# A gated attention block and a mixture of experts on one core: a new order on four engines, twelve adds moved to VectorE, turned tokens kept in DRAM

## The chip, the cores and the metric

One core of a Trainium2 chip (trn2) runs the kernel. The metric is the device time of one execution in microseconds, lower is better. Engines are named as in the profile: PE is TensorE (PEld its weight loads), DVE is VectorE, ACT is ScalarE, POOL is GpSimd, SP is SyncE, which issues most of the DMAs here.

## The reference

The input x is 4 batches of 512 tokens with 512 features. Two layers are added to it, each with a gate:

```python
def smooth_quant_linear(x, w):            # x [T, D], w [O, D]
    s = sqrt(max(colmax|x|, EPS) / max(colmax|w|, EPS))
    xs, ws = x / s, w * s
    x_scale, w_scale = rowmax|xs| / 127, rowmax|ws| / 127
    x_q, w_q = round(xs / x_scale), round(ws / w_scale)
    return x_q @ w_q.T * x_scale * w_scale.T

# each batch: layer "a" is fside (512 x 512), layer "b" is ctx (512 x 256)
h = smooth_quant_linear(layernorm(x), fside)
gate, up = split(h)
x = x + tanh(g_xattn) * smooth_quant_linear(silu(gate) * up, ctx)

# all 2048 tokens: 16 experts, the best two of each token, plus a shared expert
hidden = layernorm(x)
routed = sum over the best two e: weight_e * (silu(h @ w_gate[e]) * (h @ w_up[e])) @ w_down[e]   # I = 352
shared = (silu(h @ ws_gate) * (h @ ws_up)) @ ws_down                                             # IS = 704
x = x + tanh(g_ffn) * (routed + shared)
```

Every expert takes up to 256 tokens.

## The kernel before, in words

The function `flamingo_block` writes one program for each engine by hand, with semaphores between them. Tokens of a batch lie as 4 tiles of 128 rows.

*Stages.* The four batches go through layer a and layer b one after the other. What a batch needs on PE, ACT, DVE and POOL stands in one list of calls for each engine (POOL L576 to L625, ACT L921 to L1106, DVE L1718 to L1969, PE L2433 to L2717), and each engine works its list strictly in order. A call's name tells its step: `stats_a`, `norm_a`, `normalise_a` are the first normalisation, `amax_*`, `peaks_*`, `ratio_*`, `root_*`, `smooth_*` and `row_s` make the smoothing factors, `scale_x` and `scale_w` (L548, on POOL) apply them, `x_steps` and `w_steps` (L1395, L1347) make the steps, `quant_*` and `ints_*` round, `turn_*` transposes on PE, `product_a`/`product_b` (L2286) multiply, `dequant_a`/`dequant_b` (L1489) scale back. `add_x` (L570 to L573, on POOL) then adds the second layer's output y to x for batches 1 to 3, tile by tile, and `stats_b`, `norm_b`, `normalise_b`, `turn_y`, `x_hi`, `x_lo` make the normalised and turned tokens of the mixture of experts. Batch 0 has functions of its own (`first_*`; `first_add_x`, L1562, is already on DVE).

*Precision.* Mixture matmuls split each operand in a high and a low part of float32r and do three matmuls (`three`, L2137 to L2139). ACT makes the high part, DVE or POOL the low one (`split_gu_lo` L562, `split_d_lo` L568 on POOL; `tokens` L1716, `weights_gu` L1693 on DVE).

*Filler.* The shared expert for batches 0 to 2, six halves of 256 tokens, is done as soon as their turned tokens are there: `shared_up` and `shared_down` stand between the layer steps in PE's list and fill its time. Their ACT and DVE parts are `shared_silu`, `shared_hi`, `shared_hid` (L1665), `shared_lo` (L1673) and `sum_shared` (L1682). Before there is such work, `keep_busy(n)` (L2193 to L2196) issues n matmuls of 128x512 without any use; 45 of them in nine places (12, 2, 3, 4, 6, 1, 1, 1, 15).

*Routing.* The batches' logits are ranked (`top_two`, `count`, `positions`, `add_table`, `index` on DVE, `rank`, `table` on PE); the normalised tokens are in a DRAM scratch (`x2n_scratch`), from where POOL gathers 256 rows for each expert by indirect DMA (`gather`, L627 to L634). `turn_tokens` (L2420 to L2431) transposes them on PE, `tokens` splits them on ACT (L915 to L918) and DVE (L1711 to L1716).

*Experts and the tail.* A loop of 16 experts follows, then the shared expert for batch 3 (`TAIL`, two halves, each with two items `tail_up`/`tail_down`, so experts E to E+3 by number). For these halves SP reloads the normalised tokens from the scratch (`load_tokens`, L425 to L428), and they are turned and split once more, although batch 3's tokens were already turned in the first part. Meanwhile POOL gathers the experts' outputs for the combination by 32 indirect DMAs (`gather_rows`, L654 to L671), and DVE adds them up (`add_low` L2084, `add_high` L2091, `shared_rows`, `last_rows`).

The adds on POOL as they stand before:

```python
            def add_x(b, j):
                emptied_b(pool, unit_b(b, B_Y + j))
                pool.tensor_tensor(x2[:, b, j], x2[:, b, j], y[:, j], ALU.add).then_inc(x_added, 1)
```

Of the kernel before, what the change touches and what calls it, by code (L numbers as in the profile page):

```python
# [24 lines left out]
def flamingo_block(nc, x, guw, dw, g_x, g_f, gate_w, w_gate, w_up, w_down, s_gate, s_up, s_down, out):  # L25
# [29 lines left out]
    x2n_dram = nc.dram_tensor("x2n_scratch", (B * T, D), F32).ap()  # L55
    eo_dram = nc.dram_tensor("expert_out_scratch", (E * CAP, D), F32).ap()
# [168 lines left out]
    def unit_a(b, u):  # L225

        return A_UNITS * b + u
# [9 lines left out]
    with ExitStack() as ctx:  # L237
# [99 lines left out]
        def _(sp):  # L337
# [71 lines left out]
            load_d(0, w_down[0])  # L409
            sp.wait_ge(sh_gu, CHUNKS)  # L410
# [29 lines left out]
            load_shared(E, 0)  # L440
            load_tokens(0)
            store_eo(E - 3, 1)
# [18 lines left out]
        def _(pool):  # L461
# [82 lines left out]
            def scale_w(a):  # L544

                emptied_a(pool, unit_a(a, A_S))
                for j in range(J):
                    last = pool.tensor_tensor(w1[:, j, :], w1[:, j, :], line_a[:], ALU.mult)  # L548
                last.then_inc(scaled_w[LA], 1)

            def scale_w2(b):

                pool.wait_ge(row_s_b_done, b + 1)
                for j in range(0, J, 2):
                    last = pool.tensor_tensor(w2[:, j:j + 2, :], w2[:, j:j + 2, :], line_b[:, 0:I2].unsqueeze(1).broadcast_to((P, 2, I2)),
                                              ALU.mult)
                last.then_inc(scaled_w[LB], 1)
# [21 lines left out]
            first_scale_w(1)  # L579
            norm_a(1)  # L580
            root_b(0)
            scale_w2(0)
            split_d_lo(0)
            split_d_lo(1)
            split_d_lo(2)
            norm_a(2)
            split_gu_lo(0)
            split_gu_lo(1)
            split_gu_lo(2)
            first_norm_b(0)  # L590
            root_a(1)
            scale_w(1)
            split_gu_lo(3)
            split_gu_lo(4)
            split_d_lo(3)
            split_d_lo(4)
            first_norm_b(1)
            split_d_lo(5)
# [3 lines left out]
            scale_w2(1)  # L602
            scale_w(2)
            add_x(1, 0)
            add_x(1, 1)
            norm_a(3)
            add_x(1, 2)
            add_x(1, 3)
            norm_b(1)
            root_b(2)  # L610
            scale_w2(2)
            root_a(3)
            scale_w(3)
            add_x(2, 0)
            add_x(2, 1)
            add_x(2, 2)
            add_x(2, 3)
            norm_b(2)
            root_b(3)
            scale_w2(3)  # L620
            add_x(3, 0)
            add_x(3, 1)
            add_x(3, 2)
            add_x(3, 3)
# [11 lines left out]
            pool.wait_ge(x2n_out, 16 * B)  # L636
# [55 lines left out]
        def _(act):  # L692
# [20 lines left out]
            def normalise_a(a):  # L713

                act.wait_ge(rstd_a_done, 4 * a)
                act.wait_ge(x1_in if a == 1 else x_in, 16)
                act.wait_ge(gated_done, a)
                for j in range(J):
                    last = act.activation(xn[:, j, :], x2[:, a, j, :], ACT.Identity, bias=shift_a[:, a, j:j + 1],
                                          scale=rstd_a[:, a, j:j + 1])  # L720
                last.then_inc(xn_done, 1)

            def quantise(src, inv, done):

                for j in range(J):
                    last = act.activation(src[:, j, :], src[:, j, :], ACT.Copy, bias=MAGIC + LOW16, scale=inv[:, j:j + 1])
                last.then_inc(done, 1)
# [42 lines left out]
            def quant_x(a):  # L770

                act.wait_ge(x_steps_done[LA], a + 1)
                quantise(xn, small[LA]["x_inv"], qx_done[LA])
# [20 lines left out]
            def quant_w(a):  # L794

                act.wait_ge(w_steps_done[LA], a + 1)
                quantise(w1, small[LA]["w_inv"], qw_done[LA])
# [28 lines left out]
            def quant_g(b):  # L826

                act.wait_ge(x_steps_done[LB], b + 1)
                quantise(gated, small[LB]["x_inv"], qx_done[LB])
# [14 lines left out]
            def quant_w2(b):  # L844

                act.wait_ge(w_steps_done[LB], b + 1)
                quantise(w2, small[LB]["w_inv"], qw_done[LB])
# [7 lines left out]
            def normalise_b(b):  # L855

                act.wait_ge(rstd_b_done, 4 * b)
                for j in range(J):
                    last = act.activation(y[:, j, :], x2[:, b, j, :], ACT.Identity, bias=shift_b[:, j:j + 1],  # L859
                                          scale=rstd_b[:, j:j + 1])  # L860
                last.then_inc(x2n_done, 1)
# [42 lines left out]
            def weights_d(e, q):  # L904
# [4 lines left out]
                if isinstance(e, int) and e == 0:  # L909
                    emptied_b(act, unit_b(B - 1, B_LGT))  # L910
# [11 lines left out]
            router()  # L922
            copy_s(0)
            split_gu_hi(0)
            split_gu_hi(1)
# [4 lines left out]
            copy_w(0)  # L930
            ints_w(0, 0)
            split_gu_hi(2)
            split_gu_hi(3)
            split_d_hi(0)
            tanh()
            first_silu(0)
            first_silu(1)
            abs_w(1)
            normalise_a(1)
            copy_sb(0)  # L940
            split_d_hi(1)
            split_d_hi(2)
            split_d_hi(3)
# [1906 lines left out]
```

## Time and profile before

| what | value |
|---|---|
| median of three runs | 575.45 us (572.97 to 578.16) |
| profiled execution, its own time | 573.87 us |
| its span, first to last instruction | 571.9 us |
| mean granted clock of PE, 1.0 is 2.4 GHz | 0.951 |
| busy: PE, DVE, ACT, POOL | 518.2, 422.5, 317.0, 170.9 us |

Times in rows are microseconds from the span's start. A row of the timeline has the start, the duration, the engine, the line and the operation, out<-in with their shapes; in brackets the idle time before it and what ended it. Matmuls are pipelined, so a row's duration is longer than the step to the next row. A window row has its length, then for each engine the busy time and number of instructions (PE, PEld, DVE, ACT, POOL), then PE's mean granted clock, the DMAs' share and their GB/s.

### The profile page before, as it was taken

The numbers are of one execution on the slowest core, as the hardware profiler recorded it, in microseconds if no ns is written. First come the engines' busy times: TensorE is split into PE (matmuls) and PEld (weight loads), VectorE is DVE, ScalarE is ACT, GpSimd is POOL, SyncE is SP. The second block draws the span as 40 slices with busy tenths as digits, with TensorE's granted clock in tenths as the row PEclk, the third lists the DMA queues.
The fourth block names the chain that finished last, engine by engine and source line by source line (L and its number), as shares of the span: only waits on it lengthen the run. The fifth ranks groups of instructions, "written<-read, shape, count | busy, mean of one in ns | idle before, by whom it ended". The sixth has DMA issues, their size and how long they took to land.

```text
span 571.9 us, 9799 instructions
## 1 busy us (share of the span) xinstructions
PE 518.2 (91%) x3569; PEld 450.8 (79%) x3569; DVE 422.5 (74%) x860; ACT 317.0 (55%) x555; POOL 170.9 (30%) x189
## 2 busy tenths in 40 slices
PE   5573789999999999999899999999999999997695
PEld 2343487887898879888799999999999999986594
DVE  5889998998799695658557666666666666685487
ACT  1376176588548835352446766666666666762121
POOL 3418691373037102402222211111112200277420
PEclk9685798999999999999999999999999999999599
DMA  7950104011301130031667667777777776686345
GB/s 252 318 221 3 36 1 148 1 38 49 100 2 38 74 103 1 1 124 36 211 207 225 226 228 229 246 255 233 262 240 240 254 247 221 220 263 191 109 148 220
DMA packets 45473, 88.96 MB, mean 156 GB/s; under 512 B 4272, under 2 KB 24752, under 8 KB 44160
## 3 DMA queue, kind: packets, MB, share of 16 engines
q1 hardware_dynamic: 40320, 71.74, 37.1%
q0 software_dynamic: 5120, 16.78, 9.2%
q8 instruction: 21, 0.34, 0.3%
q14 instruction: 12, 0.10, 0.1%
HBM read 71.73 MB, written 16.78 MB: 155 GB/s over the span
## 4 chain that ended last, share of the span: by engine, by line
PE 51%; DVE 28%; ACT 7%; issue 6%; POOL 5%; another core or an unknown queue 3%; DVEq 0%; ACTq 0%; POOLq 0%
PE ps_gu L2137 9%; PE ps_gu L2138 8%; PE ps_gu L2139 8%; PE ps_d L2137 5%; PE ps_d L2138 4%; PE ps_d L2139 4%; PE ps_a L2430 2%; POOL x L573 2%; PE ps_d L2166 1%; ACT y L859 1%; DVE x L2091 1%; PE ps_a L2286 1%; PE ps_gu L2744 1%; DVE w_lo L1693 1%
## 5 line engine op out<-in xcount | busy, mean ns | idle before, releaser
L2137 PE MATMUL ps_gu<-ex_xhi,w_hi 128*128 128x256 f32 x320 | 92.6, 289 | 6.5 <-issue 3.5
L2139 PE MATMUL ps_gu<-ex_xhi,w_lo 128*128 128x256 f32 x320 | 91.9, 287 | 3.1 <-issue 3.1
L2138 PE MATMUL ps_gu<-ex_xlo,w_hi 128*128 128x256 f32 x320 | 92.1, 288 | 0.0
L2137 PE MATMUL ps_gu<-xt_hi,sw_hi 128*128 128x256 f32 x264 | 78.0, 296 | 1.8 <-DVE sh_hid L1665 1.7
L2138 PE MATMUL ps_gu<-xt_lo,sw_hi 128*128 128x256 f32 x264 | 75.6, 286 | 0.0
L2139 PE MATMUL ps_gu<-xt_hi,sw_lo 128*128 128x256 f32 x264 | 75.5, 286 | 0.0
L2137 PEld LDWEIGHTS ps_gu<-ex_xhi,w_hi 128*128 128x128 f32 x320 | 62.7, 196 | 11.9 <-issue 7.5
L2138 PEld LDWEIGHTS ps_gu<-ex_xlo,w_hi 128*128 128x128 f32 x320 | 63.0, 197 | 1.5
L2139 PEld LDWEIGHTS ps_gu<-ex_xhi,w_lo 128*128 128x128 f32 x320 | 62.9, 197 | 0.9 <-issue 0.9
L1122 ACT ACTIVATE ex_hhi<-ex_hid 128x256 fp32r<-128x256 f32 (+1 forms) x60 | 25.0, 417 | 58.7 <-DVE ex_hid L1989 57.2
L2137 PEld LDWEIGHTS ps_gu<-xt_hi,sw_hi 128*128 128x128 f32 x264 | 51.4, 195 | 4.5 <-DVE sh_hid L1665 2.7
L2137 PE MATMUL ps_d<-wd_hi,ex_hhi 128*128 128x512 f32 (+1 forms) x120 | 49.9, 416 | 4.7 <-DVE ex_hlo L1991 3.9
L629 POOL COPY idx_col<-idx 128x2 uint32 (+1 forms) x16 | 5.5, 341 | 160.6 <-PE ps_a L2430 134.5
L2138 PEld LDWEIGHTS ps_gu<-xt_lo,sw_hi 128*128 128x128 f32 x264 | 51.5, 195 | 0.8
L2139 PEld LDWEIGHTS ps_gu<-xt_hi,sw_lo 128*128 128x128 f32 x264 | 51.4, 195 | 0.0
L670 POOL DMA_INDIRECT got<-expert_out_scratch,slot_col x32 | 34.0, 1064 | 55.3 <-DMA expert_out_scratch<-eo 37.9
L1991 DVE TENSOR_TENSOR ex_hlo<-ex_hid,ex_hhi 128x256 fp32r<-128x256 f32 (+1 forms) x60 | 25.4, 424 | 30.9 <-ACT ex_hhi L1122 28.5
L2138 PE MATMUL ps_d<-wd_lo,ex_hhi 128*128 128x512 f32 (+1 forms) x120 | 47.9, 399 | 0.0
L2139 PE MATMUL ps_d<-wd_hi,ex_hlo 128*128 128x512 f32 (+1 forms) x120 | 47.6, 397 | 0.0
L1693 DVE TENSOR_TENSOR w_lo<-raw_gu,w_hi 128x1024 fp32r<-128x1024 f32 x36 | 43.9, 1219 | 0.0
L633 POOL DMA_INDIRECT xg<-x2n_scratch,idx_col x32 | 33.8, 1056 | 17.6 <-POOL idx_col L629 12.7
L899 ACT ACTIVATE w_hi<-raw_gu 128x2048 fp32r<-128x2048 f32 x18 | 34.2, 1902 | 0.2 <-DMA raw_gu<-in_L_ffn_w_up 0.2
(294 smaller groups left out, 1349.1 us busy)
## 6 DMA issues: line engine op xcount, KB each, us to landing
raw_gu<-in_L_ffn_w_gate SPq DMA_DIRECT2D x16, 704.0 KB
raw_gu<-in_L_ffn_w_up SPq DMA_DIRECT2D x16, 704.0 KB
raw_d<-in_L_ffn_w_down SPq DMA_DIRECT2D x16, 512.0 KB
expert_out_scratch<-eo SPq DMA_DIRECT2D x16, 512.0 KB, 7.2
w<-in_fside_BxS2xS SPq DMA_DIRECT2D x4, 1024.0 KB, 6.6
x2n_scratch<-y SPq DMA_DIRECT2D x4, 1024.0 KB, 4.4
raw_d<-in_L_ffn_w_down SPq DMA_DIRECT2D x16, 192.0 KB
out<-x SPq DMA_DIRECT2D x3, 1024.0 KB, 3.9
```

The source lines that it names most:

```text
L573: pool.tensor_tensor(x2[:, b, j], x2[:, b, j], y[:, j], ALU.add).then_inc(x_added, 1)
L633: pool.indirect_dma_start(xg[q][:, h, :], None, x2n_dram, bass.IndirectOffsetOnAxis(idx_col[:, q, h:h + 1], 0)).then_inc(xg_in[q], 16)
L670: pool.indirect_dma_start(got[HOME[b, n]][:, j, :], None, rows, bass.IndirectOffsetOnAxis(slot_col[:, b, j, n:n + 1], 0)).then_inc(got_in[ ...
L859: last = act.activation(y[:, j, :], x2[:, b, j, :], ACT.Identity, bias=shift_b[:, j:j + 1], scale=rstd_b[:, j:j + 1])
L899: act.activation(w_hi[q][:], raw_gu[q][:, :, :, 0:OWN], ACT.Copy)
L1122: act.activation(ex_hhi[0:k, part, :], ex_hid[0:k, (q + m) % 2, :], ACT.Copy).then_inc(ex_hi, 1)
L1693: dve.tensor_tensor(w_lo[q][:, g], raw_gu[q][:, g, :, 0:OWN], w_hi[q][:, g].bitcast(F32), ALU.subtract)
L1991: dve.tensor_tensor(ex_hlo[0:k, part, :], ex_hid[0:k, (q + m) % 2, :], ex_hhi[0:k, part, :].bitcast(F32), ALU.subtract).then_inc(ex_lo, 1)
L2137: pe.matmul(dst, a_hi, b_hi, start=start, stop=False)
L2138: pe.matmul(dst, a_hi, b_lo, start=False, stop=False)
L2139: return pe.matmul(dst, a_lo, b_hi, start=False, stop=stop)
L2430: last = pe.transpose(ps_xt[:, c, h * P:(h + 1) * P], xg[q][:, h, c * P:(c + 1) * P], ident[:])
```

## The change

- **Lists.** The four lists of calls are in a new order. `scale_w`, `scale_w2`, `normalise_a`, `normalise_b`, `quantise` (with `quant_x`, `quant_w`, `quant_g`, `quant_w2`), `stats_a` and `stats_b` are called in two halves of two tiles; their instructions are the same.
- **Adds.** `add_x` (12 instructions of 128x512) goes from POOL to DVE, after the dequantisations of its tiles.
- **Filler.** `keep_busy` has 134 matmuls in 16 places (12, 3, 11, 28, 3, 3, 6, 13, 4, 18, 2, 1, 5, 17, 2, 6).
- **Turned parts.** After the last `x_hi`/`x_lo`, SP stores batch 3's turned high and low parts in a DRAM scratch (two stores of 1 MB). In the tail, `load_tokens` loads them back, two loads of 512 KB for a half, straight into where the tail's matmuls read. The two `turn_tokens` and four `tokens` of the tail are gone. The waits on `x2n_out` count the two stores too: POOL's first gather, DVE's `weights_gu(0)`, and, newly, ACT's `weights_d(0)`.
- **First expert.** `turn_tokens(0, 0, 0)` stands five `shared_down` calls earlier on PE, `tokens(0, 0)` before the last `sum_shared` on DVE, `weights_d(0, 0)` earlier on ACT and DVE.
- **Tail.** DVE's `hidden` is cut into `hidden_product` and `hidden_low` with `add_low`/`add_high` pieces between them; the last item's `tail_up(2)` goes before its `tail_down(0)`.

```diff
+            for u in (C - 2, C - 1):
+                emptied_b(sp, unit_b(B - 1, B_X2T + u))
+            for part, turned_rows in enumerate((xt_hi, xt_lo)):
+                sp.dma_start(xt_v[part], turned_rows[(B - 1) % 2][:].bitcast(F32)).then_inc(x2n_out, 16)
...
-                sp.wait_ge(ex_xt, E - 1 + t)
-                sp.dma_start(xg[t % 2][:], x2n_v[b][:, HALF * h:HALF * (h + 1), :]).then_inc(xf_in[t % 2], 16)
+                sp.wait_ge(ex_gu, M * (E - 1 + t))
+                sp.dma_start(ex_xhi[t % 2][:].bitcast(F32), xt_v[0][:, h]).then_inc(xf_in[t % 2], 16)
+                sp.dma_start(ex_xlo[t % 2][:].bitcast(F32), xt_v[1][:, h]).then_inc(xf_in[t % 2], 16)
...
-            def add_x(b, j):
-
-                emptied_b(pool, unit_b(b, B_Y + j))
-                pool.tensor_tensor(x2[:, b, j], x2[:, b, j], y[:, j], ALU.add).then_inc(x_added, 1)
...
+            def add_x(b, j):
+
+                emptied_b(dve, unit_b(b, B_Y + j))
+                dve.tensor_tensor(x2[:, b, j], x2[:, b, j], y[:, j], ALU.add).then_inc(x_added, 1)
...
             norm_a(1)
             root_b(0)
-            scale_w2(0)
-            split_d_lo(0)
+            scale_w2(0, 0)
+            scale_w2(0, 1)
             split_d_lo(1)
+            split_gu_lo(2)
+            root_a(1)
+            first_norm_b(0)
+            scale_w(1, 0)
             split_d_lo(2)
+            scale_w(1, 1)
+            split_gu_lo(3)
...
-            pool.wait_ge(x2n_out, 16 * B)
+            pool.wait_ge(x2n_out, 16 * B + 32)
...
                 if isinstance(e, int) and e == 0:
+                    act.wait_ge(x2n_out, 16 * B + 32)
                     emptied_b(act, unit_b(B - 1, B_LGT))
...
-            keep_busy(15)
+            keep_busy(17)
+            row_rs(1)
+            row_s(1)
+            keep_busy(2)
             turn_y(0, 0)
             turn_y(0, 1)
-            row_rs(1)
-            row_s(1)
+            keep_busy(6)
             shared_up(0, 0, 0, 0)
...
             shared_down(2, 1, 3, 0)
+            turn_tokens(0, 0, 0)
             shared_down(2, 1, 3, 1)
             shared_down(2, 1, 4, 0)
             shared_down(2, 1, 4, 1)
             shared_down(2, 1, 5, 0)
             shared_down(2, 1, 5, 1)
-            turn_tokens(0, 0, 0)
...
-                    pe.wait_ge(ex_x, E + t + 1)
+                    pe.wait_ge(xf_in[t % 2], 32 * (t // 2 + 1))
...
-                    if w and t + 1 < len(TAIL):
-                        turn_tokens(E + t + 1, E // 2, (t + 1) % 2)
```

## Rows read from the trace of the kernel before

**Rows 1.** The page: busy times of the engines, and the chain that ended last

```profile
PE 518.2 (91%) x3569; PEld 450.8 (79%) x3569; DVE 422.5 (74%) x860; ACT 317.0 (55%) x555; POOL 170.9 (30%) x189
...
PE 51%; DVE 28%; ACT 7%; issue 6%; POOL 5%; another core or an unknown queue 3%; DVEq 0%; ACTq 0%; POOLq 0%
```

**Rows 2.** Windows of the span (PE, PEld, DVE, ACT, POOL, clock, DMA)

```profile
20.00:40.00 20.00, 14.17 (x75) 7.36 (x73) 18.16 (x34) 12.71 (x18) 6.57 (x8) 0.71 0.65 234
40.00:60.00 20.00, 9.50 (x52) 6.10 (x53) 18.97 (x41) 11.85 (x17) 14.38 (x12) 0.66 0.19 71
60.00:80.00 20.00, 16.75 (x108) 14.57 (x106) 17.75 (x26) 7.94 (x13) 15.63 (x11) 0.83 0.00 1
80.00:100.00 20.00, 17.16 (x113) 13.05 (x111) 18.01 (x37) 13.52 (x21) 7.51 (x7) 0.91 0.29 106
120.00:160.00 40.00, 38.85 (x289) 31.67 (x288) 34.45 (x81) 30.65 (x49) 10.25 (x13) 1.00 0.20 67
...
280.00:300.00 20.00, 17.07 (x118) 15.94 (x117) 12.04 (x19) 10.10 (x17) 5.10 (x6) 0.91 0.67 213
...
520.00:540.00 20.00, 11.59 (x63) 9.89 (x61) 5.83 (x11) 3.64 (x8) 11.04 (x12) 0.75 0.60 171
```

**Rows 3.** Timeline of VectorE, 25 to 82 us

```profile
25.30 1.10 DVE L1347 SCALAR_TENSOR_TENSOR x_step_a<-x_max_a,consts 128x2 f32<-128x2 f32 x1
...
27.75 0.16 DVE L1347 SCALAR_TENSOR_TENSOR w_step_a<-w_max_a,consts 128x2 f32<-128x2 f32 x1
...
40.22 0.69 DVE L1540 TENSOR_TENSOR gated<-gated,xn 128x512 f32<-128x512 f32 x1 [0.16 <-ACT gated L810]
...
43.12 1.22 DVE L1277 TENSOR_TENSOR abs_a<-abs_a 128x1024 f32<-128x1024 f32 x1
...
52.11 1.09 DVE L1347 SCALAR_TENSOR_TENSOR w_step_b<-w_max_b,consts 128x4 f32<-128x4 f32 x1
...
59.44 2.76 DVE L1562 TENSOR_TENSOR x<-x,y 128x1024 f32<-128x1024 f32 x1
...
78.29 2.37 DVE L1347 SCALAR_TENSOR_TENSOR w_step_a<-w_max_a,consts 128x4 f32<-128x4 f32 x1
```

**Rows 4.** Timeline of GpSimd, 56 to 76 us

```profile
56.47 7.94 POOL L562 TENSOR_TENSOR sw_lo<-raw_sgu,sw_hi 128x1024 fp32r<-128x1024 f32 x3
...
70.87 5.06 POOL L548 TENSOR_TENSOR w<-w,line_a 128x512 f32<-128x512 f32 x4 [4.03 <-ACT line_a L761]
```

**Rows 5.** Timeline of TensorE, 59 to 73 us

```profile
59.84 3.40 PE L2196 MATMUL ps_gu<-ident_b 128*128 128x512 bf16 x15
66.48 1.97 PE L2166 MATMUL ps_d<-ident,y 128*128 128x128 f32 x8 [3.25 <-DVE y L1239]
...
69.96 0.55 PE L2137 MATMUL ps_gu<-xt_hi,sw_hi 128*128 128x256 f32 x1
...
72.63 0.28 PE L2137 MATMUL ps_gu<-xt_hi,sw_hi 128*128 128x256 f32 x1
```

**Rows 6.** A window of 2 us at the start of the shared expert

```profile
70.00:72.00 2.00, 2.00 (x10) 2.00 (x10) 2.00 (x1) 1.80 (x3) 1.13 (x1) 0.50 0.05 12
```

**Rows 7.** Timeline of GpSimd, the adds of batch 3

```profile
229.86 5.24 POOL L573 TENSOR_TENSOR x<-x,y 128x512 f32<-128x512 f32 x4 [8.29 <-DVE y L1489]
```

**Rows 8.** Waits, 279 to 300 us: us in total, times, longest

```profile
PE ps_gu L2137 <- DVE ex_xlo L1716: 2.4, 1, 2.4
```

**Rows 9.** The page's DMA issues: KB each, us to landing

```profile
x2n_scratch<-y SPq DMA_DIRECT2D x4, 1024.0 KB, 4.4
```

**Rows 10.** Timeline of TensorE, the first turn of the tail

```profile
493.16 1.03 PE L2430 MATMUL ps_a<-ident,xg 128*128 128x128 f32 x8
493.95 0.36 PE L2137 MATMUL ps_gu<-ex_xhi,wa_hi 128*128 128x256 f32 x1
```

**Rows 11.** Timeline of TensorE, in the stall of the tail

```profile
529.22 0.38 PE L2137 MATMUL ps_gu<-ex_xhi,w_hi 128*128 128x256 f32 x1 [3.20 <-issue]
```

**Rows 12.** Timeline of GpSimd, the last of the first 28 gathers

```profile
533.45 0.95 POOL L670 DMA_INDIRECT got<-expert_out_scratch,slot_col  x1 [0.30 <-DMA got<-expert_out_scratch,slot_col]
```

More of the change, by code:

```diff
@@ L1839, in _ @@
             dequant_a(2, 3)
-            shared_hid(0, 1, 4)
+            token_parts(0)
             x_lo(1, 0)
             x_lo(1, 1)
-            shared_lo(0, 1, 3)
             gate_up(2)
@@ L1846, in _ @@
             x_lo(1, 3)
-            token_parts(0)
+            peaks_w2(2)
+            shared_lo(0, 1, 4)
             shared_hid(0, 1, 5)
-            shared_lo(0, 1, 4)
+            shared_hid(1, 0, 0)
+            shared_lo(0, 1, 5)
             peaks_w(3)
-            shared_hid(1, 0, 0)
             positions(0)
             slot_rows(0)
+            shared_lo(1, 0, 0)
+            sum_shared(0, 1)
             top_two(1)
+            shared_hid(1, 0, 1)
+            token_parts(1)
+            shared_hid(1, 0, 2)
@@ L1870, in _ @@
-            g_steps(2)
             amax_peaks_x(3)
             ratio_a(3)
+            smooth_b(2)
+            count(1)
+            shared_hid(1, 0, 3)
+            shared_lo(1, 0, 2)
+            shared_lo(1, 0, 3)
+            smooth_a(3)
+            scale_g(2)
+            g_steps(2)
+            shared_hid(1, 0, 4)
             w2_steps(2)
-            smooth_a(3)
-            shared_lo(1, 0, 2)
-            token_parts(1)
-            shared_hid(1, 0, 3)
+            shared_lo(1, 0, 4)
@@ L1890, in _ @@
-            shared_hid(1, 1, 0)
-            shared_lo(1, 0, 5)
+            add_x(2, 2)
+            add_x(2, 3)
+            shared_hid(1, 1, 1)
+            stats_b(2, 0)
+            stats_b(2, 1)
+            sum_shared(1, 0)
             shared_lo(1, 1, 0)
-            shared_hid(1, 1, 1)
+            shared_hid(1, 1, 2)
+            dequant_a(3, 0)
+            peaks_w2(3)
             x_lo(2, 0)
             x_lo(2, 1)
-            peaks_w2(3)
+            dequant_a(3, 1)
+            dequant_a(3, 2)
@@ L1965, in _, with hidden_product @@
             index()
+            sum_shared(2, 0)
+            shared_lo(2, 1, 1)
             shared_hid(2, 1, 3)
-            sum_shared(2, 0)
+            weights_gu(0, 0, 0)
             shared_lo(2, 1, 2)
-            weights_gu(0, 0, 0)
+            shared_hid(2, 1, 4)
+            weights_d(0, 0)
+            shared_lo(2, 1, 3)
             weights_gu(0, 0, 1)
-            shared_hid(2, 1, 4)
-            shared_lo(2, 1, 3)
+            shared_lo(2, 1, 4)
             shared_hid(2, 1, 5)
-            shared_lo(2, 1, 4)
             shared_lo(2, 1, 5)
+            tokens(0, 0)
             sum_shared(2, 1)
-            tokens(0, 0)
-            weights_d(0, 0)
-            def hidden(e, q, m):
+            def hidden_product(e, q, m):
                 part = part_at(e, m) if isinstance(e, int) else m
@@ L2435, in _ @@
             turn_w(0, 1)
+            keep_busy(3)
             turn_w(0, 2)
@@ L2792, in tail_down, with step @@
                 fill_d(w, t % 2, ROWS[part], part, m == 0 and w == 0, final, first_half_done if final and t == len(TAIL) - 1 else None)
-            def step(e, k, q, first=False, evicted=True):
+            def step(e, k, q, first=False, evicted=True, turned=True):
                 up(e, q, 0, first)
@@ L2799, in step @@
                 down(e, q, 0, evicted)
-                turn_tokens(e + 1, k + q, 1 - q)
+                if turned:
+                    turn_tokens(e + 1, k + q, 1 - q)
                 up(e, q, 2, first)
@@ L2809, in _ @@
                 step(2 * r + 2, r + 1, 0)
-            step(E - 1, E // 2 - 1, 1)
+            step(E - 1, E // 2 - 1, 1, turned=False)
             for t in range(len(TAIL)):
```

812 lines of the change are left out of this document (432 added, 380 removed).

## Prediction

> **What bounds the kernel now.** I read the page's busy times and chain of waits first, then windows of 20 us, then engine timelines where the windows show TensorE (PE) idle or at its lower clock. PE is busy 91% of the span and the chain runs over it for 51%, over VectorE (DVE) for 28% [rows 1]. The windows say where each holds [rows 2]. From 20 to 60 us PE works 14.2 and 9.5 of 20 us while VectorE is busy 18.2 and 19.0: there VectorE is the bound. From 60 to 100 both are nearly full, but PE still loses 3.2 and 2.8 us to idling, and the granted clock is 0.83 and 0.91. From 120 to 160 PE works 38.85 of 40 at clock 1.00: only PE's own work counts. In 520 to 540 PE is down to 11.6 of 20 at clock 0.75, a stall by itself. So what the change does to VectorE pays before 100 us, between 280 and 288, and in the tail; between 100 and 280 it can only cost.
>
> The base of the sum is the profiled execution, 573.87 us. The median of the three timed runs is 575.45, 1.6 above it, and I add that at the end. About 1% (5.7 us) is what a measurement here can tell from no change.
>
> **Part A, the head up to the first shared-expert matmul (69.96 us).** In rows 3 a VectorE operation with two operands in SBUF sometimes takes far longer than the same operation elsewhere: 1.10 and 1.09 us for a tiny step that costs 0.16, and 2.76 us for an add of 128x1024 whose size costs 1.22. GpSimd was at work each time (its 7.94 us block of three splits starts at 56.47 [rows 4]). That is 0.94 + 0.93 + 1.54 = 3.4 us in which VectorE stood held on the path. The new order puts GpSimd's splits elsewhere, and moves one reduction of 512 (about 0.69, priced by the add at 40.22 [rows 3]) behind the first dequantisations. Sum 4.1; I take −4. The bounds: −1.9 if the long add is still hit, −4.8 if a second operation of 0.69 leaves the path too. PE follows one for one, because it waits 3.25 us for VectorE's normalised rows just before [rows 5].
>
> **Part B, the clock at the start of the shared expert.** After that 3.25 us wait PE works at the half level (1.2 GHz): its first shared matmul takes 0.55 us, the one at 72.63 takes 0.28, and the window 70 to 72 has PE full at 0.50 [rows 5, 6]. From 69.96 to 72.63 half the speed loses 2.7 / 2 = 1.3. keep_busy goes from 45 to 134 matmuls without use, among them 17 + 2 + 6 between the last product and this point, where 15 stood. At full clock one costs 3.40/15 = 0.227 us [rows 5], so 28 take 6.4, 18 take 4.1, 17 take 3.9: about the gaps that they stand in. They are hidden by PE's own waiting. I take −1.3; bounds −1.3 and 0. What they cost when not hidden is the third rival.
>
> **Part C, batch 1's weights (80 to 100 us).** PE idles 2.84 us there and the clock 0.91 loses 20 x 0.09 = 1.8, together 4.6 [rows 2]. The cause lies earlier: GpSimd scales batch 1's weights only at 70.87, after its three splits, and VectorE's tiny w_step after it is held 2.37 us instead of 0.16 [rows 3, 4]. In the new list root_a(1) and the first half of scale_w(1) come ahead of the remaining splits. Moving that list by hand with these durations puts the end of the scaled steps 7.8 us earlier, 4 of which are part A's. I take −3.4, most of what PE loses; bounds −1 and −4.6.
>
> **Part D, twelve adds moved from GpSimd to VectorE.** On GpSimd four take 5.24 us [rows 7]; on VectorE one costs about 0.69, the add of this size at 40.22 [rows 3]. That is 12 x 0.69 = 8.3 us more on VectorE, and 5.24 − 2.8 = 2.5 us less from a batch's last dequantisation to its statistics, which PE's filler hides. VectorE has 40 − 34.45 = 5.6 us free in 120 to 160 and a batch brings 2.8, so the adds fit, but late shared_hid or shared_lo calls can hold PE. I take +1; bounds 0 and +8.3, all of it on the path. The calls cut in halves have the same number of instructions: 0.
> The trace shows the interference: the three holds of VectorE fall on GpSimd's work [rows 3, 4]. The Trainium skill says the same in "SBUF — State Buffer", section "Who interferes with whom": a VectorE instruction with two SBUF inputs contends with a GpSimd instruction that reads SBUF, and the one that issues first holds the shared port for its whole length. It speaks against moving these adds, since both their inputs lie in SBUF. An estimate from that page: each add is held for half of a GpSimd add of 1.3 us, 12 x 0.65 = 8 us more on VectorE; the second rival below is worked out without it.
>
> **Part E, the first expert's tokens.** At the end of the shared work PE waits 2.4 us for VectorE's split of the turned tokens [rows 8], and the window 280 to 300 has the clock at 0.91, 20 x 0.09 = 1.8 us more [rows 2]; together 4.2. turn_tokens(0) goes five shared_down calls ahead, which gives ScalarE and VectorE some 3 us of PE work to hide in, and VectorE's tokens(0) goes ahead of the last sum_shared. Bounds −4.2 and 0 (if the gather of the first tokens, or the rows of routing before it, is not there earlier); I take −3.
> In the same place ScalarE's weights_d(0) gets a wait for the turned parts in DRAM, and GpSimd's first gather and VectorE's weights_gu(0) wait for 32 more. The stores are 2 MB; 1 MB of normalised rows landed in 4.4 us [rows 9], so about 9 us after the last x_lo. Queued behind ScalarE's wait are shared_hi(2, 1, 0) and all that feeds PE's shared_down calls of the last half. From the last turn_y to the first of these calls PE's list has 14 shared_up and shared_down calls of at least 6 matmuls; at 38.85/289 = 0.134 us each [rows 2] that is 11 us or more, which covers the 9. I take 0, with +5 as the other bound, if the stores start late.
>
> **Part F, the tail.** Two turn_tokens leave PE: each 0.79 us from its first matmul to the next one [rows 10]; 2 x 0.79 = 1.6. The ScalarE and VectorE splits of these tokens go too, but other work hides them. load_tokens is now 1 MB for each half, instead of 512 KB, and lies an expert ahead, so it costs nothing. hidden cut into product and low with adds between them keeps VectorE's idle time useful, off PE's path. −1.6; bounds 0 (if the stall below ends when it ends today) and −4.8 (if the 3.20 us before 529.22 [rows 11], which ended just as the second tokens' split was done, goes with them).
>
> **Sum.** −4 − 1.3 − 3.4 + 1 − 3 − 1.6 = −12.3. 573.87 − 12.3 = 561.6 for the profiled execution, and 1.6 more for the median: **563 us**. By the parts' bounds its own range is 555 to 569.
>
> **Rivals.**
> 1. *The tail's stall goes as well.* In 520 to 540 PE idles 8.4 us and loses 20 x 0.25 = 5 to the clock [rows 2]. It stops even between matmuls with no wait in between, and recovers a few us after GpSimd's train of indirect gathers ends (the last of 28 at 533.45 [rows 12]). For it: the change takes the tokens' turn, their splits and one wait out of just this stretch. Against it: the gathers, which look like the cause, stay. Worth about 13: 550.
> 2. *VectorE becomes the bound in the middle.* Each moved add may wait for a GpSimd operation of 1.3 us (a quarter of rows 7), or fall ahead of a hidden product that PE needs. Then part D costs 8.3 rather than 1, the routing tables come late and part E gives nothing: 563 + 7.3 + 3 = 573. For it: VectorE is busy 86% in 120 to 160. Against: GpSimd is left with little else there.
> 3. *The fillers overshoot: slower.* At half level a filler takes twice its 0.227 us [rows 5]. The seven larger groups (28, 18, 17, 13, 11, 6, 6) hold 99, so they are 99 x 0.227 = 22 us longer than the gaps they are counted for if PE runs the whole head at the lower level; some 5 us of that falls into idling that PE has anyway: 563 + 17 = 580. It turns the sign from 12 us of overshoot on. For it: the clock was 0.71 and 0.66 in just these windows [rows 2]. Against: the fillers are there to keep PE working without pause, and 15 of them ran at 0.227 each from 59.84.
> 4. *The new order does not do what it says:* the holds of part A come back at other places, since an order laid out beforehand meets GpSimd and DMA at other times. Only E and F are left: 571.
>
> **How the numbers follow.** Forecast 0.58, rival 1 0.18, rival 2 0.12, rival 3 0.07, rival 4 0.05. The likeliest gives the predicted time. The range of 8 in 10 goes from 549, which takes in rival 1, to 572, which takes in rival 4 and half of rival 2. Faster by over 1% (below 569.7): forecast, rival 1 and a little of rival 2, 0.78. Within 1%: rival 4 and most of rival 2, 0.15. Slower: rival 3, 0.07.
>
> **What would show it.** Right: the first shared-expert matmul near 66 us at clock 1.00; no VectorE step near 1.1 us in the head; PE idle under 1 us in batch 1's stretch; no wait for ex_xlo at the first expert; the middle as full as before; the stall still there, some 13 us earlier. Wrong: fillers 0.45 apart over the head (rival 3); PE waits for sh_hid or sh_hlo between 100 and 260 (rival 2); a tail without idle (rival 1); a ScalarE wait of some us at weights_d(0) with PE waiting behind it.

## The result, and the profile after

The changed kernel takes 556.0 us, median of ten runs (546.5 to 567.0), against 576.0 us for the kernel before (570.4 to 578.7, ten runs). The ratio of the fast runs is 0.954 (0.947 to 0.961), without the changed kernel's runs of 555.9 us and more, six of its ten; by the medians of all ten it is 0.965. The experiments take up this spread. The forecast was 563 us, 12.4 us faster; measured are 20 us by the medians, and 26.6 us by the ratio. The profiled execution took 548.3 us, its span is 546.2 us, the clock 0.995.

The page (busy times, the chain) and windows as in [rows 1, 2]:

```profile
PE 521.0 (95%) x3642; PEld 446.2 (82%) x3642; DVE 417.2 (76%) x876; ACT 313.3 (57%) x553; POOL 154.3 (28%) x177
...
PE 53%; DVE 29%; issue 7%; ACT 5%; DMA 3%; POOL 1%; another core or an unknown queue 1%; DVEq 0%; SPq 0%; ACTq 0%; POOLq 0%
```

```profile
20.00:40.00 20.00, 18.09 (x111) 9.12 (x110) 19.24 (x39) 13.36 (x20) 12.87 (x11) 1.00 0.71 260
40.00:60.00 20.00, 17.31 (x94) 8.14 (x93) 18.50 (x45) 12.52 (x18) 8.34 (x6) 1.00 0.14 49
60.00:80.00 20.00, 19.38 (x164) 17.01 (x163) 18.85 (x39) 12.30 (x22) 14.29 (x16) 1.00 0.00 1
80.00:100.00 20.00, 20.00 (x126) 15.52 (x125) 18.09 (x45) 14.84 (x21) 6.01 (x5) 1.00 0.31 106
...
120.00:160.00 40.00, 38.49 (x274) 32.43 (x273) 32.93 (x87) 24.15 (x38) 2.42 (x5) 0.96 0.16 53
...
520.00:540.00 20.00, 17.88 (x118) 15.68 (x116) 16.47 (x31) 5.41 (x14) 11.18 (x9) 1.00 0.75 249
```

The granted clock is 1.00 from 20 to 100 us, where [rows 2] had 0.66 to 0.91; from 80 to 100 us PE loses nothing any more; from 120 to 160 it loses a little more than before, and the clock is 0.96 there; and the stretch 520 to 540 has 17.9 us of PE's work in place of 11.6. VectorE is still full to 100 us: the head is still its own.

VectorE's timeline, beside [rows 3]:

```profile
23.67 0.50 DVE L1379 SCALAR_TENSOR_TENSOR x_step_a<-x_max_a,consts 128x2 f32<-128x2 f32 x1
...
25.52 0.16 DVE L1379 SCALAR_TENSOR_TENSOR x_step_a<-x_max_a,consts 128x2 f32<-128x2 f32 x1
...
49.11 0.16 DVE L1379 SCALAR_TENSOR_TENSOR w_step_b<-w_max_b,consts 128x4 f32<-128x4 f32 x1
...
57.01 1.21 DVE L1594 TENSOR_TENSOR x<-x,y 128x1024 f32<-128x1024 f32 x1
...
72.67 0.17 DVE L1379 SCALAR_TENSOR_TENSOR w_step_a<-w_max_a,consts 128x4 f32<-128x4 f32 x1
```

The four holds (1.10, 1.09, 2.76, 2.37 us) are gone, these operations are at their price alone; the first x_step, 0.29 us before, now takes 0.50. That GpSimd held them shows in how they end in the kernel before: three of the four end within 0.02 us of the end of a block of GpSimd's work (26.40 and 26.39, 53.20 and 53.18, 80.66 and 80.64 us). In GpSimd's timeline after, beside [rows 4], the splits stand singly, and batch 1's weights are scaled at 62.43 in place of 70.87.

```profile
53.26 2.36 POOL L573 TENSOR_TENSOR sw_lo<-raw_sgu,sw_hi 128x1024 fp32r<-128x1024 f32 x1 [4.45 <-ACT sw_hi L707]
...
62.43 2.51 POOL L557 TENSOR_TENSOR w<-w,line_a 128x512 f32<-128x512 f32 x2 [1.06 <-ACT line_a L765]
```

TensorE's timeline, beside [rows 5]:

```profile
56.99 3.83 PE L2275 MATMUL ps_gu<-ident_b 128*128 128x512 bf16 x17
...
62.47 1.38 PE L2245 MATMUL ps_d<-ident,y 128*128 128x128 f32 x8 [0.32 <-DVE y L1265]
...
65.35 0.36 PE L2216 MATMUL ps_gu<-xt_hi,sw_hi 128*128 128x256 f32 x1 [0.21 <-DVE xt_lo L1606]
```

17 fillers take 3.7 us to the next matmul, 0.22 each; the wait of 3.25 us is 0.32; the first shared-expert matmul starts at 65.35 in place of 69.96, at full speed.

By milestones the two profiled executions differ so: first shared-expert matmul −4.6 us, first expert's first matmul 282.9 to 271.3, −11.6; the start of the last group of down matmuls 565.8 to 538.1, −27.7; the end of the span −25.7. So some 12 us come before the experts, and some 14 to 16 in the tail, where the forecast had 1.6.

### The profile page after: what moved, and what is told of

Same layout as the page of the kernel before. It is cut to its first block, busy times and chain, and to the rows that moved or that the text cites. A ratio compares the mean times of both kernels' runs of the same rounds, so it can differ in the third digit from the quotient of the medians.

```text
span 546.2 us, 9961 instructions
## 1 busy us (share of the span) xinstructions
PE 521.0 (95%) x3642; PEld 446.2 (82%) x3642; DVE 417.2 (76%) x876; ACT 313.3 (57%) x553; POOL 154.3 (28%) x177
## 3 DMA queue, kind: packets, MB, share of 16 engines
q0 software_dynamic: 5120, 16.78, 9.5%
## 4 chain that ended last, share of the span: by engine, by line
PE 53%; DVE 29%; issue 7%; ACT 5%; DMA 3%; POOL 1%; another core or an unknown queue 1%; DVEq 0%; SPq 0%; ACTq 0%; POOLq 0%
PE ps_gu L2216 9%; PE ps_gu L2218 9%; PE ps_gu L2217 9%; PE ps_d L2216 6%; PE ps_d L2217 5%; PE ps_d L2218 5%; PE ps_a L2506 2%; DMA w<-in_fside_BxS2xS 2%; DVE x L2153 1%; PE ps_gu L2827 1%; DMA raw_gu<-in_L_ffn_w_up 1%; DVE y L1521 1%; DVE sh_hid L1702 1%; PE ps_a L2365 1%; PE ps_d L2245 1%
## 5 line engine op out<-in xcount | busy, mean ns | idle before, releaser
L2216 PE MATMUL ps_gu<-ex_xhi,w_hi 128*128 128x256 f32 x320 | 90.5, 283 | 0.5 <-DVE wb L1737 0.5
L2217 PE MATMUL ps_gu<-ex_xlo,w_hi 128*128 128x256 f32 x320 | 90.4, 283 | 0.0
L2218 PE MATMUL ps_gu<-ex_xhi,w_lo 128*128 128x256 f32 x320 | 90.4, 282 | 0.0
L2216 PEld LDWEIGHTS ps_gu<-ex_xhi,w_hi 128*128 128x128 f32 x320 | 61.1, 191 | 2.5 <-issue 0.9
L2217 PEld LDWEIGHTS ps_gu<-ex_xlo,w_hi 128*128 128x128 f32 x320 | 61.1, 191 | 1.6
L2218 PEld LDWEIGHTS ps_gu<-ex_xhi,w_lo 128*128 128x128 f32 x320 | 61.2, 191 | 0.0
L671 POOL DMA_INDIRECT got<-expert_out_scratch,slot_col x32 | 36.9, 1153 | 50.7 <-DMA expert_out_scratch<-eo 37.8
L634 POOL DMA_INDIRECT xg<-x2n_scratch,idx_col x32 | 35.4, 1106 | 17.6 <-POOL idx_col L630 12.7
L2275 PE MATMUL ps_gu<-ident_b 128*128 128x512 bf16 x134 | 33.9, 400 | 3.6 <-POOL fold L493 3.6
```

What stands on the lines that cost most here:

```text
L634: pool.indirect_dma_start(xg[q][:, h, :], None, x2n_dram, bass.IndirectOffsetOnAxis(idx_col[:, q, h:h + 1], 0)).then_inc(xg_in[q], 16)
L671: pool.indirect_dma_start(got[HOME[b, n]][:, j, :], None, rows, bass.IndirectOffsetOnAxis(slot_col[:, b, j, n:n + 1], 0)).then_inc(got_in[ ...
L2216: pe.matmul(dst, a_hi, b_hi, start=start, stop=False)
L2217: pe.matmul(dst, a_hi, b_lo, start=False, stop=False)
L2218: return pe.matmul(dst, a_lo, b_hi, start=False, stop=stop)
L2275: pe.matmul(ps_gu[:, 1, :], ident_b[:], ident_b[:].unsqueeze(1).broadcast_to((P, J, P)), start=True, stop=True)
```

## Experiments

**First round, with the gathers as they are.** Each undoes one part of the change, or does one alone.

*e1: the turned parts undone.* From the changed kernel, the stores, the loads back and their waits go, and the tail's tokens are loaded, turned and split again:

```diff
-                sp.dma_start(ex_xhi[t % 2][:].bitcast(F32), xt_v[0][:, h]).then_inc(xf_in[t % 2], 16)
-                sp.dma_start(ex_xlo[t % 2][:].bitcast(F32), xt_v[1][:, h]).then_inc(xf_in[t % 2], 16)
...
+                sp.dma_start(xg[t % 2][:], x2n_v[b][:, HALF * h:HALF * (h + 1), :]).then_inc(xf_in[t % 2], 16)
...
+                        if w and t + 1 < len(TAIL):
+                            turn_tokens(E + t + 1, E // 2, (t + 1) % 2)
```

> The changed kernel with the turned parts undone alone: no store of them, the tail's tokens loaded, turned on TensorE and split on ScalarE and VectorE again. Theory A (the tail's stall lived on this loop of turn, split and wait, and left with it): the stall of some 13 us is back, time some 14 us above the changed kernel, near 562, PE busy about 12 of 20 us in one window of the tail. Rival B (the stall went for another reason, such as VectorE's new order in the tail): only the two turns come back, +1.6 us, near 551, and no such window.

Measured: 550.0 us (549.1 to 565.5, five runs), ratio to before 0.954 (0.949 to 0.960). In its trace PE works 20.00 of 20 us from 520 to 540, with the turn back in place. Theory A fell: the turn does not bring the stall. Two of the five runs are long (559.0 and 565.5), so the stall is not gone for good.

*e4: the same part alone, on the kernel before* (the edit the other way round).

> The kernel before with one part of the change: batch 3's turned parts stored and loaded back in the tail, no turn and no split there; lists, fillers, adds and VectorE's order as before. Theory A (this part takes the stall away): 13 to 16 us faster than the kernel before, near 560, PE busy 18 or more in every 20 us window of the tail. Rival B (it takes only the two turns): 1.6 to 3 us faster, the stall still there.

Measured: 572.9 us (572.2 to 574.5), 3.6 under the kernel before (576.5); ratio 0.995 (0.991 to 1.000). Its window 520 to 540 has 9.5 us of PE at clock 0.67: the stall is all there. This is rival B, 0.6 us over its upper end; the stall does not need the turn.

*e2: the adds back on GpSimd*, before each norm_b.

```diff
-                dve.tensor_tensor(x2[:, b, j], x2[:, b, j], y[:, j], ALU.add).then_inc(x_added, 1)
...
+                pool.tensor_tensor(x2[:, b, j], x2[:, b, j], y[:, j], ALU.add).then_inc(x_added, 1)
```

> The changed kernel with the twelve adds back on GpSimd, ahead of each norm_b. Theory A (the adds fit into VectorE's free time, the move is worth little): within 1.5 us of the changed kernel, VectorE's busy time 8 us less. Rival B (the adds cost VectorE as much as they take): 5 to 8 us faster. Rival C (GpSimd's reads would hold VectorE): 3 us or more slower, with VectorE steps of 0.16 us lengthened beside the adds.

Measured: 554.9 us (553.1 to 563.6). The total says nothing by itself, for the trace holds two opposite things: the first expert starts at 267.7 us, 3.6 earlier than in the changed kernel, and the tail stalls. The windows of this kernel's tail:

```profile
520.00:540.00 20.00, 14.27 (x67) 12.55 (x68) 9.88 (x18) 4.20 (x11) 6.26 (x7) 0.66 0.49 158
```

*e3: 45 fillers* (12, 2, 3, 4, 6, 1, 1, 1, 15) in the new lists.

```diff
-            keep_busy(28)
+            keep_busy(2)
...
-            keep_busy(18)
```

> The changed kernel with 45 filler matmuls in the places of the old list, in place of 134. Theory A (the fillers hold the granted clock up in the head and thereby shorten PE's steps on its path): clock of the stretch 20 to 60 us back near 0.7, first shared-expert matmul 1.5 to 3 us later, and 1.3 us more lost to the half level after it, 3 to 4 us in all. Rival B (the head is VectorE's, the clock does not matter there): the first shared-expert matmul within 0.5 us, time within 1.5 us.

Measured: 567.9 us (563.2 to 570.0). Its first shared-expert matmul starts at 68.89, 3.5 later than with 134; its clock from 40 to 60 us is 0.74. In the head this is theory A, and larger than its 1.5 to 3 us. VectorE's timeline shows how: between 29 and 37 us it now waits 0.74, 1.09 and 0.21 us for PE's turns and first product, where in the changed kernel it does not wait. But at the first expert it is only 1.5 us behind (272.8), and its tail stalls too:

```profile
40.00:60.00 20.00, 9.70 (x52) 5.83 (x51) 18.01 (x42) 14.19 (x19) 7.67 (x8) 0.74 0.27 104
520.00:540.00 20.00, 11.60 (x43) 9.59 (x43) 7.66 (x15) 3.16 (x8) 9.47 (x10) 0.68 0.52 151
```

So the stall comes and goes in the tail with edits that are nowhere near it. The next runs go for its cause.

**Second round: what the stall is.** In the kernel before, TensorE's timeline and ScalarE's timeline show it in two rows: PE's last matmul into a bank, and the ScalarE operation that waits for it.

```profile
523.81 0.28 PE L2744 MATMUL ps_gu<-ex_xhi,wb 128*128 128x256 f32 x1
```

```profile
522.55 0.38 ACT L1118 ACTIVATE ex_silu<-ps_gu 128x256 f32<-128x256 f32 x1 [4.03 <-remote]
...
536.82 0.38 ACT L1116 ACTIVATE ex_up<-ps_gu 32x256 f32<-32x256 f32 x1 [8.92 <-remote]
```

The matmul is recorded as ending at 524.09, and ScalarE can go on only at 536.82: PE's signal is 12.7 us late, while PE itself has gone on with other work to 526 us. Before 512 us these signals came within 0.04 us. Then PE stops too: for 3.20 us until the second tokens are split [rows 11], whose turn ScalarE saw 5.2 us late, and then in the middle of a bank, between matmuls where the program waits for nothing. TensorE's timeline shows the longest such stop:

```profile
532.88 0.41 PE L2138 MATMUL ps_gu<-ex_xlo,w_hi 128*128 128x256 f32 x1
535.31 0.37 PE L2139 MATMUL ps_gu<-ex_xhi,w_lo 128*128 128x256 f32 x1 [2.02 <-issue]
```

*e5: no gathers.* On the kernel before, the 32 indirect gathers of the experts' outputs are left out:

```diff
-                    pool.indirect_dma_start(got[HOME[b, n]][:, j, :], None, rows,
-                                            bass.IndirectOffsetOnAxis(slot_col[:, b, j, n:n + 1], 0)
-                                            ).then_inc(got_in[n][b][j], 16)
+                    pool.memset(got[HOME[b, n]][:, j, :], 0.0).then_inc(got_in[n][b][j], 16)
```

> The kernel before; the 32 indirect gathers of the experts' outputs in the tail are left out, GpSimd writes zeros to their buffers instead, so the routed part of the output is missing. Theory A (TensorE's late signals and its stall in the tail come from the gathers' traffic): no stall, 520 to 540 full at clock 1.00, time 12 to 15 us under the kernel before, near 562. Rival B (the stall is in TensorE's and VectorE's own chain or program): within 3 us of the kernel before, stall still there.

*e9: plain loads* in their place, same bytes, same queue, same issue points.

```diff
+                    at = (4 * k + j) * P
+                    pool.dma_start(got[HOME[b, n]][:, j, :], eo_dram[at % ((E - 1) * CAP - P):at % ((E - 1) * CAP - P) + P, :]).then_inc(got_in[n][b][j], 16)
```

> The kernel before; the 32 indirect gathers replaced by 32 plain loads of as many contiguous rows, issued by GpSimd at the same places, so the rows combined are other rows. Theory A1 (it is the bytes into SBUF and their place in time): stall as before, within 3 us. Rival A2 (it is the indirect gathers' own descriptors, one row each): no stall, 12 to 15 us faster than the kernel before.

Measured: e5 561.6 us (557.8 to 563.8), e9 560.4 us (557.7 to 562.0), against 576.0 for the kernel before beside them. The window of e5, then of e9:

```profile
520.00:540.00 20.00, 20.00 (x142) 18.69 (x141) 17.46 (x30) 5.50 (x15) 2.43 (x6) 1.00 0.13 53
```

```profile
520.00:540.00 20.00, 20.00 (x144) 18.77 (x143) 16.95 (x30) 6.46 (x15) 5.47 (x10) 1.00 0.62 207
```

PE is full at clock 1.00 in both. On GpSimd's queue e9 moves the same 16.78 MB in the same 5120 packets as the kernel before, half of them in the tail (e5 has 8.39 MB in 2560), so neither bytes nor packets do it. The times of theory A and rival A2 hold: the stall, 15.6 us in the median, belongs to the indirect gathers. What about them does it is not separated: GpSimd itself also works longer for a gather (1.06 us) than for a plain load (0.55).

*e6: VectorE's old order in the tail*, hidden uncut, on the changed kernel.

```diff
-            hidden_product(E + 1, 1, 0)
-            add_low(0, range(1, 2))
-            hidden_low(E + 1, 1, 0)
-            add_low(0, range(2, J))
...
+            hidden(E + 1, 1, 0)
+            add_low(0, range(1, J))
```

> The changed kernel with VectorE's tail as before: hidden uncut, add_low and add_high pieces after it as in the old list. Theory A (the new order in VectorE's tail lets TensorE run on, it is what shortened the stall): 8 to 15 us slower than the changed kernel, 558 to 565 in all its runs. Rival B (the stall's length is a matter of when it happens): times in the changed kernel's own spread of 546 to 567, median within 4 us.

Measured: 560.5 us (556.8 to 565.6), between the theories: no run under 556.8, where half of the changed kernel's are under 556. Not conclusive.

*e7: the kernel before with 146 fillers*, in its own gaps.

```diff
-            keep_busy(2)
+            keep_busy(28)
...
+            keep_busy(18)
...
-            keep_busy(15)
+            keep_busy(31)
```

> The kernel before with 146 filler matmuls in place of 45, in its own gaps: nothing else changed. Theory A (fillers alone keep the clock up in the head and bring 2 to 4 us there; the tail stays): clock 1.00 from 20 to 70 us, first shared-expert matmul at 66 to 68 us, time 571 to 573. Rival B (fillers stand in the way, the head has no gap for them): first shared-expert matmul after 70 us, time 577 or more. Rival C (fillers also act on the tail's stall): 560 or less.

Measured: 572.5 us (560.1 to 578.1, eleven runs). The clock is 1.00 to 70 us and the first shared-expert matmul starts at 68.2, 1.8 earlier: theory A in the head. VectorE's holds stay (the add takes 2.83 us), and from 80 to 100 PE still has 17.11 of 20 us. The profiled execution is one of the two lowest runs (562.4), and PE works 18.02 of 20 us from 520 to 540 at clock 1.00 in it: with the old lists, too, the stall can be short.

**Third round: the parts without the stall.** The changed kernel with plain loads in the tail (p1), and five kernels with one edit more; the runs of one kernel then lie within 0.5 to 5.3 us of each other. The edit is e9's, with the one named.

> The changed kernel with the 32 indirect gathers of the tail replaced by 32 plain loads of contiguous rows at the same places (other rows are combined). This takes the stall out of both sides. Theory A (outside the stall the change is worth about the predicted 12 us): 545 to 549 in all runs, 12 to 15 us under the kernel before with the same replacement (560.4). Rival B (the change mostly shortens the stall): 554 or more.

> The changed kernel with plain loads in the tail and the twelve adds back on GpSimd. Theory A (the move to VectorE costs time in the middle, as the earlier run's first expert at 267.7 instead of 271.3 us says): 3 to 4 us faster than the changed kernel with plain loads. Rival B (what is gained before the experts is lost behind): within 1 us of it.

> The changed kernel with plain loads in the tail and 45 fillers in place of 134. Theory A (fillers are worth the 1.5 us that the first expert's start showed, the rest was the stall): 1 to 3 us slower than the changed kernel with plain loads. Rival B (fillers are worth more than 10 us without any stall too): 8 us or more slower.

> The changed kernel with plain loads in the tail, turn_tokens(0) behind the last shared_down and VectorE's tokens(0) behind the last sum_shared again. Theory A (the earlier turn hides the split and keeps the clock up): PE waits some 2.4 us for ex_xlo at the first expert and the clock falls after it, 3 to 4 us slower than the changed kernel with plain loads. Rival B (the first expert waits for something else by now, its weights or the gather): within 1 us.

> The changed kernel with plain loads in the tail and the tail's tokens loaded, turned and split again. Theory A (part F is worth the two turns): 1.5 to 2 us slower than the changed kernel with plain loads (545.2). Rival B (the turned parts give more, since the split's chain is on TensorE's path): 3 us or more.

> The changed kernel with plain loads in the tail and VectorE's tail in the old order, hidden uncut. Theory A (the cut keeps ScalarE's high part and VectorE's low part from waiting behind long adds: TensorE's waits for ex_hlo in the tail go from 0.9 back to about 3 us): 2 to 3 us slower than 545.2. Rival B (the cut matters only inside the stall): within 0.7 us.

| kernel, all with plain loads | median (range) us | against p1 |
|---|---|---|
| e9, the kernel before | 560.4 (557.7 to 562.0) | +15.2 |
| p1, the changed kernel | 545.2 (544.3 to 547.1) | |
| p2, adds on GpSimd | 542.9 (542.6 to 543.4) | −2.3 |
| p3, 45 fillers | 548.9 (548.7 to 549.2) | +3.7 |
| p4, first turn late | 547.1 (545.7 to 551.0) | +2.0 |
| p5, turned again in the tail | 548.6 (546.4 to 549.0) | +3.4 |
| p6, hidden uncut | 544.6 (544.2 to 548.0) | −0.6 |

p1 to p4 ran on one chip, e9 and p5, p6 on two others; the kernel before had medians of 574.8 to 576.1 on the three, so a difference across chips is good to about 1 us.

p1: theory A, a little more than forecast; the two profiled executions differ by 13.3 us (559.0 and 545.7). p2: the move of the adds costs 2.3 us, between the theories; from 120 to 160 us PE works 38.39 us in p1 and 39.82 in p2. The longest wait of PE that p1 has there and p2 has not is one of 1.2 us for ScalarE's copy of the logits. TensorE's timeline of the changed kernel has it too:

```profile
142.32 1.06 PE L2439 MATMUL ps_d<-fold,line_b 32*128 32x16 f32 x8 [1.19 <-ACT line_b L886]
```

p3: between the theories, near A. p4: two of the three to four us in the median, with runs that overlap p1's; the waits table of the first expert has the old wait again, but the clock stays at 1.00 from 270 to 290:

```profile
PE ps_gu L2215 <- DVE ex_xlo L1752: 2.4, 1, 2.4
```

p5: 3.4 us by the medians, as rival B has it, with e4's 3.6 beside it; but it ran on another chip, and its trace says less. From the first expert's first matmul to the end of the span it takes 275.3 us, and the five other kernels of this round 273.1 to 273.5: some 2 us, nearer to theory A. p6: rival B: the cut hidden is worth nothing without the stall.

**Fourth round: the density of the gathers.** At most 2 or 3 gathers are open at once in place of 4; s2 and s3 on e2's kernel, s5 on the kernel before, s6 on the changed one.

```diff
-    AHEAD = 4
+    AHEAD = 3
```

> The changed kernel with the adds on GpSimd and the indirect gathers in the tail, at most 2 of them open instead of 4, so GpSimd's train is sparser. Theory A (the lag of TensorE's signals grows with the density of GpSimd's indirect gathers): TensorE's signals less late, no stall in most runs, 544 to 551 unless the last gathers end after TensorE. Rival B (the number of rows gathered counts, not how dense): 553 to 564 as with 4 open.

> The same with at most 3 gathers open. Theory A: between the kernels with 2 and 4 open, 545 to 556. Rival B: 553 to 564.

> The kernel before with one edit: at most 3 indirect gathers open in the tail in place of 4. Theory A (the density of GpSimd's gathers sets TensorE's stall): most of the 15 us stall goes, 561 to 569. Rival B (the shorter stall of the changed kernel with 3 open came from its own lists, not from the density): within 3 us of the kernel before.

> The changed kernel with one edit: at most 3 gathers open. Theory A: 547 to 553 in all runs, some 2 us over the kernel that has the adds on GpSimd as well (549.35 or less there). Rival B: the changed kernel's own spread, 546 to 567.

| kernel | 4 open | 3 open | 2 open |
|---|---|---|---|
| before | 576.0 (570.4 to 578.7) | s5 566.6 (563.2 to 567.6) | |
| changed | 556.0 (546.5 to 567.0) | s6 550.4 (547.0 to 553.2) | |
| changed, adds on GpSimd | e2 554.9 (553.1 to 563.6) | s3 549.4 (545.7 to 550.3) | s2 566.5 (564.8 to 567.2) |

With 2 open, TensorE's and ScalarE's timelines show the signal as prompt as anywhere: the last matmul of the bank is recorded as ending at 518.40, and ScalarE goes on at 518.43.

```profile
518.12 0.28 PE L2827 MATMUL ps_gu<-ex_xhi,wb 128*128 128x256 f32 x1
```

```profile
518.43 0.38 ACT L1163 ACTIVATE ex_up<-ps_gu 32x256 f32<-32x256 f32 x1 [2.46 <-PE ps_gu L2827]
```

But now the gathers come too late. Waits of s2 from 500 to 552 us:

```profile
DVE x L2153 <- DMA got<-expert_out_scratch,slot_col: 14.0, 8, 3.6
...
PE ps_d L2216 <- DVE ex_hlo L2050: 8.9, 2, 5.6
```

VectorE's adds wait for rows, the hidden parts queue behind the adds, and PE waits for them: theory A for the signals, but the time is lost to its own exception, as the last gather starts at 555.7, after PE's last matmul. With 3 open the times are lower in all three kernels, by 10 us in the kernel before (577.2 beside s5), and the runs lie closer together. For s5 and s3 every run is below all runs with 4 open in the table; for s6 this rests on the median, as its five runs lie within the changed kernel's range. s3 beats the changed kernel and the kernel before in the median: 549.4 us, ratio to before 0.954 (0.949 to 0.959) with all five of its runs at 550.3 or less. Of the runs here it is the version to keep.

## Why the prediction was wrong

The direction, and the sum of the parts before the experts, came out; the size of the whole did not. Outside the stall the change is worth 560.4 − 545.2 = 15.2 us, forecast 12.3. The step that failed is part F with the first rival, "the stall still there, some 13 us earlier": the forecast kept the stall whole. It is 576.0 − 560.4 = 15.6 us in the kernel before, 556.0 − 545.2 = 10.8 in the changed kernel's median, and 548.3 − 545.2 = 3.1 in its profiled execution. So 5 us of the measured 20 came from there, and 12 in the profiled execution.

- **Part A** (−4): −4.6 by the first shared-expert matmul. The reason was half of it. The holds did go, and with 45 fillers they are gone but for one of 0.90 us, and yet e3 starts that matmul at 68.9 and p3, with the same lists, at 68.5. The old lists start it between 69.3 and 70.0 in their five executions, with fillers at 68.2 (e7), the new lists with 134 fillers between 65.3 and 65.7: the order alone brings about 1 us, the fillers alone some 1.4, both together about 4. PE's transposes and products on VectorE's path run at the granted clock, 0.66 to 0.71 before and 1.00 after, and the forecast gave the fillers nothing here. That −4 came out is in part luck. Over the whole kernel the fillers are worth 3.7 (p3).
- **Part B** (−1.3): the clock is 1.00 from 60 to 80 us. That the fillers brought this is not shown, nor that the order did: with 45 fillers the new lists have 1.00 (e3) and 0.91 (p3) there, and the old lists 0.83 (rows 2), 0.91 (e4, e9) and 1.00 (e5, s5). The term was read from one execution, and others of the same lists do not have it.
- **Part C** (−3.4): from 80 to 100 PE's loss of 4.6 us is gone. The 1.8 us of it from the clock were again those of one execution (e4, e5, e9 and s5 have 1.00 there). The idle 2.9 us stay in e7 with the old lists, and are 0.4 and 0 with the new lists and 45 fillers (e3, p3): the lists took them away. The scaled steps of batch 1 end at 72.84 in place of 80.66, the 7.8 us of the forecast; that this late scaling was the cause fits, but was not changed by itself.
- **Part D** (+1): 2.3 (p2). The bounds held. 1.2 us of it is PE's wait for the copy of the logits, which the forecast did not have; the clock from 120 to 160 us, after that wait, is 1.00 in p1, 0.96 in the changed kernel and 0.91 in p6. The second rival's mechanism did not occur: the twelve adds take 0.677 to 0.691 us on VectorE, none was held. The Trainium skill's rule in "SBUF — State Buffer", section "Who interferes with whom", that two-input VectorE instructions contend with GpSimd's reads, agrees with the holds that went when GpSimd's work moved (2.76 to 1.21 us); that none of the adds was held fits GpSimd's 2 to 10 us of work in 40 there.
- **Part E** (−3): 2.0 in the median (p4), by runs that overlap. The wait of 2.4 us was right; the clock's part was not, as it stays up in p4 without the edit. What is late next is the weights of the second expert: ScalarE waits 4.4 us for them in the changed kernel, and PE 1.2 for ex_hlo after that. That wait is there without the stores of the turned parts, too (4.3 us in p5), and behind ScalarE's new wait for the stores, 1.8 us, PE does not wait: the stores cost nothing here.
- **Part F** (−1.6), but for the stall: 3.4 to 3.6 by the medians (p5, e4). In the tail it is some 2 us by the traces, the two turns and a little of the waits around them. Another 1.1 lies ahead of the first expert's first matmul (270.6 us in p1, 271.7 in p5; 281.8 in e4 against 282.9 before), and is not the edit's: the changed kernel's lists start it at 270.6 with the clock at 1.00 from 120 to 160 us (p1), at 271.3 to 271.7 with 0.96, with the turned parts and without them (the changed kernel, e1, e6, s6, p5), and at 273.0 with 0.91 (p6); the old lists start it between 280.6 (e5) and 282.9.
- **Rivals.** The first came true in the time of the best runs and not by its reason: the tail without its turn stalls as before (e4), and with it the stall can be short (e1). What it had against itself, that the gathers look like the cause, was the cause. The third did not occur: but for the first twelve, which both lists have and which are some 0.4 us apart, the fillers are some 0.22 apart.
- **Its own range.** The 569 "by the parts' bounds" keeps D, E and F at the values taken; with their own bounds the sum would end near 586.

Open is why the same train of 32 gathers stalls PE for 15 us in the kernel before, and between 1 and 22 in the changed one. By the same kernels with plain loads it is 10 to 21 us with the adds, the fillers or VectorE's tail undone (e2, e3, e6) and 1 to 17 without the turned parts (e1). The runs of the one changed kernel differ as much, so no part of the change is shown to shorten it. No trace of a long run of the changed kernel itself was taken. What it is in the chip that makes TensorE's signals late was not found, and that the recording takes part in it was not tried.

## What to carry to other kernels

Before a term is kept as "the same as today", its cause should be found: 15.6 us of this kernel were a stall that no part of the change was made for, and a run with plain loads in place of the gathers would have told it. When times of one kernel spread by 4%, take the source of the spread out on both sides, and then compare the parts: e2 and e3 say little, p2 and p3 say it within 1 us. A loss to the clock that is read from one execution should be read from a second one before it is put into a sum: the clock's terms in parts B and C went that way. And matmuls without use are not only a matter of the clock afterwards: where short TensorE steps stand on another engine's path, they shorten these steps as well.

## What the runs showed of the hardware

- TensorE's signals reached ScalarE up to 12.7 us late while GpSimd issued indirect gathers some 1.25 us apart, and within 0.05 us with at most two gathers open (s2), or with plain loads of the same bytes and packets on the same queue (e9). The lag builds up over the train: in the kernel before the first gather is issued at 495.7, and the first late signal is that for the bank which PE left at 515.0, 1.7 us late, the next 3.1, that of the turned tokens 5.2, the last 12.7. In the profiled execution of the changed kernel the same signals are 0.6 to 3.1 us late.
- In the same stretch PE itself stopped for 1.13 and 2.02 us between matmuls of one bank, where its program has no wait.
- A VectorE step with two operands in SBUF that took 1.10 us in place of 0.16 ended at 26.40 us, GpSimd's scaling of four tiles beside it at 26.39.
- With 134 fillers the granted clock of TensorE stayed at 1.00 from 20 to 100 us, although much of what it did had no use; with 45 fillers in the same lists (e3) it was 0.67 to 0.79 in each window of 10 us from 20 to 60.
